# A fused attention and adapter kernel: one table fetched a tile earlier, the bias column made by TensorE, the last tile's quarters in another order

## The chip, the cores and the metric

The kernel runs on the 8 cores of one Trainium2 chip. The batch of 128 sequences (32 tokens of 512 channels each) is split among them, 16 sequences per core. The metric is the device time of the slowest core in microseconds (us), the median of several runs.

## What is computed

For each sequence, with x of 32 x 512:

```
a  = gelu((x * channel_mask)^T W_sess[session] + b_sess[session]) W2 + b2      # hidden size 64, per sequence
a  = a^T * time_mask                                                            # back to 32 x 512
q, k, v = a w_attn^T                                                            # 32 heads of 16, rope on q and k
y  = softmax(causal(q k^T / 4)) v + gate * softmax(q ak^T / sqrt(512)) av       # ak, av: 10 adapter rows through w_attn
x1 = x + y w_proj^T
y2 = x1 W_lora[adapter]^T                                                       # one of 8 tables of 512 x 512, per sequence
z  = round((round(y2 / s_in) * s_in) (w_ffn * w_scale)^T + bias) / s_out)       # integers
out = x1 + z
```

## The kernel before

Each core has its 16 sequences in 4 tiles (`TILES`) of 4 sequences (`BPT`), so that a tile has 128 rows. One program per engine is written out by hand, with semaphores between them (`done(engine, name, t)` waits until step `name` of tile t is done; `so_far` is the same for a half of the last tile). Matrix products in three passes take a high and a low part of each operand (`ath` and `atl` are the high and low part of the transposed activations a, `wqk`, `wv`, `wp`, `wf` the weights).

**Start.** TensorE runs nine warm-up products (L520), chooses the session weights (L526, L533 for the session bias), then `hidden(0)` (L281), five filling products (L537), `condition(0)` (L298), three filling products and `turn_a(0)` (L313). Between the last two products VectorE adds the bias b2 and applies the time mask (`a_out`, L784). The bias is a column of 128 partitions, `b2col`. ScalarE's queue loads it in four DMAs (L596), 32 values to 32 partitions each, one copy for each sequence of a tile, after the constants, the session bias and two loads of W2, and ahead of the adapter rows (`ad`).

**Tables.** Each sequence n needs one table of 1 MB (`table(n)`), fetched by GpSimd with an indirect DMA (L1022). Tables 0 to 11 go to five slots of the tile `lora`, table n to slot n % 5; tables 12 to 15 have their own place (`late`). Tile t uses tables 4t to 4t + 3 in `adapt(t)` (L489). In loop step t, which does the attention of tile t and the adapter and forward product of tile t - 1, GpSimd waits until `adapt(t - 1)` is done and the prefix weights of tile t are turned, and then fetches the next tables: 5 to 8 in step 1, 9 to 11 in step 2. Tables 12 and 13 are fetched after the query and key product of the last tile, 14 and 15 after table 11. After the fetches of a step GpSimd adds the output bias of tile t - 1 (L1010), ScalarE rounds (L672), VectorE adds x1 (L927) and SyncE stores.

**Last tile.** It works in two column halves (`parts(3)` is 2). TensorE turns x1 (L476), makes y2 for half 0 and half 1 (`adapt(3)`, L489), then turns both quantised halves (`turn_q(3)`, L500) and makes the forward product for output half 0 (from input half 0, then input half 1) and output half 1 (`feed_forward(3)`, L513). VectorE quantises a half as soon as its y2 is done (L912), and after both halves makes their low parts (`q_low`, L918); ScalarE makes the high parts (`q_high`, L668). VectorE alone finishes each output half in four linked steps (L936 to L939: scale, bias, round, add x1), and SyncE stores each half (L267).

Of the kernel before, what the change touches and what calls it, by code (L numbers as in the profile page):

```python
# [30 lines left out]
LATE = 4  # L31
VW = HD + 1
# [51 lines left out]
def build(nc, x, ints_d, w_sess, b_sess, w2, b2, w_qkv, w_proj, ad_t, gating, w_lora, w_ffn, bias, w_scale, in_scale, out_scale,  # L84
# [6 lines left out]
    with ExitStack() as es:  # L91
# [28 lines left out]
        ath, atl = sb("ath", [P, TILES, KC, P], F32R), sb("atl", [P, TILES, KC, P], F32R)  # L120
# [41 lines left out]
        with ExitStack() as early:  # L162
            se = lambda name, shape, dt=F32: early.enter_context(nc.sbuf_tensor("s_" + name, shape, dt))
            wsess, wbd = se("wsess", [P, 2, HID]), se("wbd", [P, TILES, 2, HID])
            places, inside_1 = se("places", [P, CH]), se("inside_1", [P, CH])
        inside = [work[:, :], inside_1[:, :], o[0][:, :], o[1][:, :]]
# [3 lines left out]
        names = ("rows_ready places_ready lens_ready inside_ready onehot_ready selected w_chosen w_placed warm_ready zeroed v_zeroed ones_placed hbias_done hbias_ready h_done gelu_done a_done a_out a_turned "  # L170
# [4 lines left out]
                 "z_done scaled biased rounded out_done steps").split()  # L175
# [6 lines left out]
        lora_in = [sem(f"lora_in_{s}") for s in range(SLOTS)]  # L182
        late_in = [sem(f"late_in_{s}") for s in range(LATE)]

        def table(n):

            if n >= BATCH - LATE:
                return late[:, n - (BATCH - LATE), :]
            return lora[:, n % SLOTS, :]

        def arrival(n):

            if n >= BATCH - LATE:
                return late_in[n - (BATCH - LATE)], 16
            return lora_in[n % SLOTS], 16 * (n // SLOTS + 1)
# [16 lines left out]
        def columns(t, k):  # L212
            w = CH // parts(t)
            return slice(w * k, w * (k + 1))
# [57 lines left out]
        def _(pe):  # L272
# [43 lines left out]
            def product_in(t, third, c, first):  # L316
                for n, (a, b) in enumerate(passes):
                    if first and n == 1:
                        pe.wait_ge(S["lo_w"], c + 1)
                    if n == 2 and c == 0:  # L320
                        done(pe, "at_low", t)
                    w = wv[b][:, c, :] if third == B_V else wqk[b][:, c, third * CH:(third + 1) * CH]
                    m = pe.matmul(ps[:, third, :], (ath, atl)[a][:, t, c, :], w,  # L323
                                  start=(c == 0 and n == 0), stop=(c == KC - 1 and n == 2))
                return m
# [152 lines left out]

            def adapt(t):

                for b in range(BPT):
                    pe.wait_ge(*arrival(BPT * t + b))
                for k in range(parts(t)):
                    to = columns(t, k)
                    for h in range(parts(t)):
                        so_far(pe, "xt_kept", t, h)
                        for c in chunks(t, h):
                            for b in range(BPT):
                                m = pe.matmul(ps[rows_of(b), Y2[k], to], work[:, c * P + TOK * b:c * P + TOK * (b + 1)],  # L489
                                              table(BPT * t + b)[:, c * CH + to.start:c * CH + to.stop],  # L490
                                              start=(c == 0), stop=(c == KC - 1), skip_group_check=True)
                    m.then_inc(S["y2_done"], 1)

            def turn_q(t):
                if t == TILES - 1:
                    whole(pe, "x1_done", t)
                for k in range(parts(t)):
                    so_far(pe, "quant_done", t, k)
                    for c in chunks(t, k):
                        m = pe.transpose(ps[:, QT(t)[k], chunk(c)], o[t % 2][:, chunk(c)], ident)  # L500
                    m.then_inc(S["q_turned"], 1)

            def feed_forward(t):
                if t == 0:
                    pe.wait_ge(S["wf_low"], KC)
                whole(pe, "quant_done", t)
                for k in range(parts(t)):
                    to = columns(t, k)
                    for h in range(parts(t)):
                        for n, (a, b) in enumerate(passes):  # L510
                            so_far(pe, ("q_high", "q_low")[a], t, h)
                            for c in chunks(t, h):
                                m = pe.matmul(ps[:, Z[k], to], (qh, ql)[a][:, c, :], wf[b][:, c, to], start=(n == 0 and c == 0),  # L513
                                              stop=(n == 2 and c == KC - 1), skip_group_check=True)
                    m.then_inc(S["z_done"], 1)
# [25 lines left out]
            fill(FILL[0])  # L541
            condition(0)
# [42 lines left out]
            adapt(TILES - 1)  # L585
            turn_q(TILES - 1)
            feed_forward(TILES - 1)

        @block.scalar
        def _(act):  # L590
# [4 lines left out]
            for b in range(BPT):  # L595
                act.dma_start(b2col[rows_of(b), :], b2.rearrange("(p a) -> p a", a=1)).then_inc(b2_in, 16)  # L596
# [18 lines left out]
            def at_high(t):  # L615
                done(act, "a_turned", t)
                act.activation(flat_c(ath[:, t, :, :]), ps[:, B_AT[t], :], ACT.Copy).then_inc(S["at_high"], 1)  # L617
# [52 lines left out]
            def round_z(t):  # L670
                done(act, "biased", t)
                act.activation(o[t % 2][:, :], o[t % 2][:, :], ACT.Copy, bias=MAGIC).then_inc(S["rounded"], 1)  # L672
# [50 lines left out]
            q_high(TILES - 1)  # L723

        @block.vector
        def _(dve):
# [11 lines left out]
            def setup():  # L738
                dve.memset(warm[:, :], 0.0).then_inc(S["warm_ready"], 1)
                dve.memset(w2bd[0:HID, TOK:HID], 0.0)  # L740
# [37 lines left out]
            def a_out(t):  # L778
                if t >= 2:
                    done(dve, "a_turned", t - 2)  # L780
                done(dve, "a_done", t)
                dve.wait_ge(b2_in, 16 * BPT)
                dve.wait_ge(S["inside_ready"], t + 1)
                dve.scalar_tensor_tensor(am[t % 2][:, :], ps[:, B_A[t], :], b2col[:, 0:1], inside[t], ALU.add,  # L784
                                         ALU.mult).then_inc(S["a_out"], 1)

            def at_low(t):
                done(dve, "at_high", t)
                dve.tensor_tensor(flat_c(atl[:, t, :, :]), ps[:, B_AT[t], :], flat_c(ath[:, t, :, :]).bitcast(F32),
                                  ALU.subtract).then_inc(S["at_low"], 1)  # L790
# [138 lines left out]
            def finish_last():  # L929

                t = TILES - 1
                for k in range(parts(t)):
                    to = columns(t, k)
                    z = o[t % 2][:, to]
                    so_far(dve, "z_done", t, k)
                    link(dve.tensor_tensor(z, ps[:, Z[k], to], ws[:, to], ALU.mult))  # L936
                    link(dve.tensor_tensor(z, z, bi[:, to], ALU.add))
                    link(dve.tensor_scalar(z, z, MAGIC, -MAGIC, ALU.add, ALU.add))
                    dve.tensor_tensor(z, z, x1[:, t, to], ALU.add).then_inc(S["out_done"], 1)  # L939
# [59 lines left out]
        def _(pool):  # L999
# [8 lines left out]
            def add_bias(t):  # L1008
                done(pool, "scaled", t)
                pool.tensor_tensor(o[t % 2][:, :], o[t % 2][:, :], bi[:, :], ALU.add).then_inc(S["biased"], 1)  # L1010
# [39 lines left out]
            for t in range(1, TILES):  # L1050
# [18 lines left out]
                add_bias(t - 1)  # L1069

# [34 lines left out]
```

## Time and profile before

| | us |
|---|---|
| median of 3 runs (lowest, highest) | 139.81 (139.23, 140.33) |
| the profiled run | 139.1 |
| its longest span (core 2) | 136.9 |
| its shortest span (core 6) | 131.3 |
| TensorE busy on core 2 | 123.4 (90% of the span) |
| VectorE, ScalarE, GpSimd busy on core 2 | 86.0, 54.9, 46.8 |

The span of a core runs from its first to its last instruction. The time of the run is longer than the longest span by what lies around it, 2.2 us here. Rows give an operation's start within the span of its core. "PEld" is TensorE loading weights.

### The profile page before, as it was taken

Reading aid. Unit: us, or ns where it says so; the run is one execution under the profiler, and the core shown is the slowest. Engines: PE = TensorE matmul, PEld = TensorE weight load, DVE = VectorE, ACT = ScalarE, POOL = GpSimd, SP = SyncE. Lnnn points to the kernel's source line nnn. Section 1 sums busy time; section 2 is a strip of 40 time slices with the busy share of each in tenths; the row PEclk is TensorE's granted clock in tenths of the full one; section 3 lists DMA queues with packets and bytes.
Section 4 is the critical chain, followed back from the end, with each engine's and each line's share of the span. In section 5 each row is a group of like instructions: output and inputs, shape, how many; then the busy total and the mean of one; then the engine's idle time right before and its main releaser. Section 6 shows DMA issues by size and latency. Waiting matters only on the chain.

```text
span 136.9 us, 2937 instructions; the slowest of 8 cores (131.3 to 136.9 us)
## 1 busy us (share of the span) xinstructions
PE 123.4 (90%) x1227; PEld 85.8 (63%) x1227; DVE 86.0 (63%) x163; ACT 54.9 (40%) x89; POOL 46.8 (34%) x44
## 2 busy tenths in 40 slices
PE   6993899998999969999999999999999888799980
PEld 2630375544885757887398688837887536696570
DVE  2750774889949982887995398735437835243373
ACT  0270480599813667320729114071811662204100
POOL 7493005067697700002427600480881020021000
PEclk9999599999999999999999999999999999999999
DMA  2787980999999940000006999599799997001002
GB/s 38 239 212 228 316 298 12 274 193 338 274 381 362 311 178 5 5 0 0 0 5 194 314 287 335 184 280 268 204 290 273 306 386 213 5 5 51 28 5 77
DMA packets 8093, 25.22 MB, mean 184 GB/s; under 512 B 2440, under 2 KB 2832, under 8 KB 6032
## 3 DMA queue, kind: packets, MB, share of 16 engines
q0 software_dynamic: 2304, 16.78, 39.9%
q1 hardware_dynamic: 4736, 8.19, 19.1%
q10 hardware_dynamic: 1040, 0.06, 0.5%
q8 instruction: 10, 0.16, 0.5%
q14 instruction: 3, 0.02, 0.0%
HBM read 23.98 MB, written 1.05 MB: 183 GB/s over the span
## 4 chain that ended last, share of the span: by engine, by line
PE 69%; DMA 9%; DVE 6%; issue 5%; POOL 5%; ACT 3%; DVEq 0%; ACTq 0%; POOLq 0%
PE ps L323 21%; PE ps L489 11%; DMA s_lora<-in_w_lora,s_lora_rows 9%; PE ps L465 6%; PE ps L513 5%; PE ps L281 3%; PE ps L520 3%; PE ps L446 2%; PE ps L406 2%; PE ps L298 2%; PE ps L436 2%; POOL s_wp_lo L1018 2%; PE ps L425 2%; PE ps L415 2%; PE ps L526 2%
## 5 line engine op out<-in xcount | busy, mean ns | idle before, releaser
L1022 POOL DMA_INDIRECT s_lora<-in_w_lora,s_lora_rows x12 | 12.1, 1008 | 21.4 <-DMA s_lora<-in_w_qkv 10.2
L624 ACT ACTIVATE s_vbd<-ps 32x512 f32<-32x512 f32 x14 | 8.5, 606 | 15.7 <-PE ps L323 15.5
L323 PE MATMUL ps<-s_wqk_hi,s_ath 128*128 128x512 f32 x32 | 13.3, 415 | 0.0
L323 PE MATMUL ps<-s_wqk_lo,s_ath 128*128 128x512 f32 x32 | 12.6, 395 | 0.0
L323 PE MATMUL ps<-s_wqk_hi,s_atl 128*128 128x512 f32 x32 | 12.6, 395 | 0.0
L489 PE MATMUL ps<-s_lora,s_work 128*32 128x512 f32 x96 | 10.9, 595 | 1.3 <-DMA s_lora<-in_w_lora,s_lora_rows 1.3
L1006 POOL TENSOR_TENSOR s_pa<-s_pa,s_sma 128x320 f32<-128x320 f32 x4 | 3.5, 872 | 22.5 <-DVE s_sma L876 22.4
L323 PEld LDWEIGHTS ps<-s_wqk_hi,s_ath 128*128 128x128 f32 x32 | 6.1, 191 | 4.3 <-issue 3.1
L905 DVE TENSOR_TENSOR s_x<-s_x,ps 128x512 f32<-128x512 f32 (+1 forms) x5 | 2.9, 580 | 8.3 <-PE ps L465 8.3
L829 DVE TENSOR_TENSOR s_kbd<-ps,s_cst 128x512 f32<-128x512 f32 x8 | 5.2, 687 | 4.7 <-PE ps L323 4.7
L489 PEld LDWEIGHTS ps<-s_lora,s_work 128*32 128x32 f32 x96 | 3.0, 109 | 7.7 <-issue 7.7
L1022 POOL DMA_INDIRECT s_late<-in_w_lora,s_lora_rows x4 | 3.8, 942 | 10.3 <-PE ps L323 9.4
L323 PEld LDWEIGHTS ps<-s_wqk_hi,s_atl 128*128 128x128 f32 x32 | 6.0, 188 | 1.4
L323 PEld LDWEIGHTS ps<-s_wqk_lo,s_ath 128*128 128x128 f32 x32 | 6.1, 192 | 1.2
L1014 POOL TENSOR_TENSOR s_wv_lo<-s_lora,s_wv_hi 128x512 fp32r<-128x512 f32 x4 | 5.0, 1274 | 4.9 <-ACT s_wv_hi L605 4.9
L323 PE MATMUL ps<-s_wv_hi,s_ath 128*128 128x512 f32 x16 | 6.5, 407 | 0.0
L652 ACT ACTIVATE s_paT<-ps 80x512 f32<-80x512 f32 x4 | 2.4, 594 | 10.3 <-PE ps L425 10.3
L617 ACT ACTIVATE s_ath<-ps 128x512 fp32r<-128x512 f32 x4 | 2.4, 593 | 10.0 <-PE ps L313 10.0
L1010 POOL TENSOR_TENSOR s_o_even<-s_o_even,s_bi 128x512 f32<-128x512 f32 x2 | 2.6, 1288 | 11.1 <-DVE s_o_even L923 11.1
L882 DVE STREAM_TRANSPOSE s_pT<-s_pr 128x512 f32<-128x512 f32 x8 | 5.5, 701 | 1.3 <-ACT s_pr L643 1.3
L323 PE MATMUL ps<-s_wv_lo,s_ath 128*128 128x512 f32 x16 | 6.3, 396 | 0.0
L323 PE MATMUL ps<-s_wv_hi,s_atl 128*128 128x512 f32 x16 | 6.3, 395 | 0.0
(153 smaller groups left out, 300.3 us busy)
## 6 DMA issues: line engine op xcount, KB each, us to landing
s_lora<-in_w_qkv SPq DMA_DIRECT2D x4, 512.0 KB, 9.3
s_x<-in_x SPq DMA_DIRECT2D x4, 256.0 KB, 10.8
s_lora<-in_w_qkv SPq DMA_DIRECT2D x1, 1024.0 KB, 14.7
s_wp_raw<-in_w_proj SPq DMA_DIRECT2D x1, 1024.0 KB, 7.2
s_wf_raw<-in_w_ffn SPq DMA_DIRECT2D x1, 1024.0 KB
out_rows<-s_o_even SPq DMA_DIRECT2D x2, 256.0 KB
s_ws<-in_w_scale SPq DMA_DIRECT2D x1, 256.0 KB, 16.8
s_bi<-in_bias SPq DMA_DIRECT2D x1, 256.0 KB, 24.6
```

What stands on the lines that cost most here:

```text
L281: m = pe.matmul(ps[:, B_H[t][j], :], wbd[r, t, :, :].rearrange("p a h -> p (a h)"), x1[r, t, :], start=True, stop=True)
L323: m = pe.matmul(ps[:, third, :], (ath, atl)[a][:, t, c, :], w, start=(c == 0 and n == 0), stop=(c == KC - 1 and n == 2))
L465: m = pe.matmul(ps[:, PROJ[k], columns(t, k)], (yh, yl)[a][:, c, :], wp[b][:, c, columns(t, k)], start=(n == 0 and c == 0), stop=(n == 2 a ...
L489: m = pe.matmul(ps[rows_of(b), Y2[k], to], work[:, c * P + TOK * b:c * P + TOK * (b + 1)], table(BPT * t + b)[:, c * CH + to.start:c * CH ...
L513: m = pe.matmul(ps[:, Z[k], to], (qh, ql)[a][:, c, :], wf[b][:, c, to], start=(n == 0 and c == 0), stop=(n == 2 and c == KC - 1), skip_gro ...
L520: pe.matmul(ps[:, B_V, :], warm[:, 0:P], warm[:, :], start=True, stop=True)
L624: m = act.activation(vbd[r, :, b, 0:HD], ps[r, B_V, :].rearrange("p (h d) -> p h d", d=HD), ACT.Copy)
L829: dve.tensor_tensor(heads(rot)[:, :, :, lo:lo + half], heads(ps[:, B_Q:B_K + 1, :])[:, :, :, hi:hi + half], table("sin")[:, :, :, lo:lo + ...
L882: dve.transpose(pT[:, k, :, :].rearrange("p h q -> p (h q)"), pr[:, k, :, :].rearrange("p h q -> p (h q)")).then_inc(S["tr_done"], 1)
L1006: pool.tensor_tensor(pa[:, :, :], pa[:, :, :], sma[:, :].unsqueeze(2).broadcast_to([P, HEADS, AD]), ALU.mult).then_inc(S["norma_done"], 1)
L1014: pool.tensor_tensor(wv[1][:, c, :], wq_raw[:, c, 2 * CH:], wv[0][:, c, :].bitcast(F32), ALU.subtract).then_inc(S["v_low"], 1)
L1022: pool.indirect_dma_start(table(n), None, lora_src, bass.IndirectOffsetOnAxis(ap=lora_rows[:, n:n + 1].bitcast(U32), axis=0)).then_inc(arr ...
```

## The change

Three parts.

The tables get fixed homes (`HOMES`). Table 9 goes to a new place, `extra`, which lies over the transposed activations of tiles 0 and 1 (`at_first`, so `ath` and `atl` are split in two pairs). It is fetched in step 1, after table 8 and after a wait for the values product of tile 1. Step 2 fetches only tables 10 and 11, to slots 4 and 0.

The bias is loaded as one row of 128 values in one DMA of ScalarE's queue. TensorE multiplies it with a single 1 (set by VectorE) after the five filling products and ahead of `condition(0)`; VectorE copies the column to `b2col` ahead of `a_out(0)`.

In the last tile the order on TensorE becomes: y2 of half 0; y2 of half 1 without its last chunk; transposes of quantised half 0; the last chunk of y2's half 1; output half 0 from input half 0; transposes of half 1; output half 1 from input half 0; output half 0 from input half 1; output half 1 from input half 1. The first output half is scaled on VectorE, gets its bias on GpSimd, is rounded on ScalarE and finished on VectorE between the round and the last addition of the second half.

```diff
+HOMES = (0, 1, 2, 3, 4, 0, 1, 2, 3, SLOTS, 4, 0)
...
-        ath, atl = sb("ath", [P, TILES, KC, P], F32R), sb("atl", [P, TILES, KC, P], F32R)
+        with ExitStack() as early:
+            extra = early.enter_context(nc.sbuf_tensor("s_extra", [P, KC * CH], F32))
+        at_first = [sb("ath_first", [P, 2, KC, P], F32R), sb("atl_first", [P, 2, KC, P], F32R)]
+        at_later = [sb("ath_later", [P, 2, KC, P], F32R), sb("atl_later", [P, 2, KC, P], F32R)]
...
-            return lora[:, n % SLOTS, :]
+            return extra[:, :] if HOMES[n] == SLOTS else lora[:, HOMES[n], :]
...
+            def adapt_part(t, k, cs):
+                to = columns(t, k)
+                for c in cs:
+                    so_far(pe, "xt_kept", t, c * parts(t) // KC)
+                    for b in range(BPT):
+                        m = pe.matmul(ps[rows_of(b), Y2[k], to], work[:, c * P + TOK * b:c * P + TOK * (b + 1)],
+                                      table(BPT * t + b)[:, c * CH + to.start:c * CH + to.stop],
+                                      start=(c == 0), stop=(c == KC - 1), skip_group_check=True)
+                if c == KC - 1:
+                    m.then_inc(S["y2_done"], 1)
...
+            def forward_part(t, k, h):
+                to = columns(t, k)
+                for n, (a, b) in enumerate(passes):
+                    so_far(pe, ("q_high", "q_low")[a], t, h)
+                    for c in chunks(t, h):
+                        m = pe.matmul(ps[:, Z[k], to], (qh, ql)[a][:, c, :], wf[b][:, c, to], start=(n == 0 and c == 0),
+                                      stop=(n == 2 and c == KC - 1), skip_group_check=True)
+                if h == parts(t) - 1:
+                    m.then_inc(S["z_done"], 1)
...
+            def finish_tile():
...
+                adapt_part(t, 0, range(KC))
+                adapt_part(t, 1, range(KC - 1))
+                whole(pe, "x1_done", t)
+                turn_q(t, 0)
+                adapt_part(t, 1, range(KC - 1, KC))
+                forward_part(t, 0, 0)
+                turn_q(t, 1)
+                forward_part(t, 1, 0)
+                forward_part(t, 0, 1)
+                forward_part(t, 1, 1)
...
+            def spread_bias():
+
+                pe.wait_ge(b2_in, 16)
+                pe.wait_ge(S["one_ready"], 1)
+                pe.matmul(ps[:, B_S + 1, 0:1], b2row[:, :], one[:, :], start=True, stop=True).then_inc(S["column_done"], 1)
...
             fill(FILL[0])
+            spread_bias()
             condition(0)
...
-            for b in range(BPT):
-                act.dma_start(b2col[rows_of(b), :], b2.rearrange("(p a) -> p a", a=1)).then_inc(b2_in, 16)
+            act.dma_start(b2row[:, :], b2.rearrange("(a p) -> a p", a=1).to_broadcast([BPT, TOK])).then_inc(b2_in, 16)
...
+            round_z(TILES - 1, columns(TILES - 1, 0))
...
+                if t == 0:
+                    dve.wait_ge(S["column_done"], 1)
+                    dve.tensor_copy(b2col[:, :], ps[:, B_S + 1, 0:1]).then_inc(S["column_ready"], 1)
                 done(dve, "a_done", t)
-                dve.wait_ge(b2_in, 16 * BPT)
+                dve.wait_ge(S["column_ready"], 1)
...
+                so_far(dve, "z_done", t, 0)
+                dve.tensor_tensor(z[:, first], ps[:, Z[0], first], ws[:, first], ALU.mult).then_inc(S["scaled"], 1)
+                so_far(dve, "z_done", t, 1)
+                link(dve.tensor_tensor(z[:, second], ps[:, Z[1], second], ws[:, second], ALU.mult))
+                link(dve.tensor_tensor(z[:, second], z[:, second], bi[:, second], ALU.add))
+                dve.tensor_scalar(z[:, second], z[:, second], MAGIC, -MAGIC, ALU.add, ALU.add).then_inc(S["last_rounded"], 1)
+                done(dve, "rounded", t)
+                dve.scalar_tensor_tensor(z[:, first], z[:, first], -MAGIC, x1[:, t, first], ALU.add, ALU.add).then_inc(S["out_done"], 1)
+                dve.wait_ge(S["last_rounded"], 1)
+                dve.tensor_tensor(z[:, second], z[:, second], x1[:, t, second], ALU.add).then_inc(S["out_done"], 1)
...
-                    for n in range(SLOTS + BPT * (t - 1), min(SLOTS + BPT * t, BATCH - LATE)):
+                    for n in ((5, 6, 7, 8, 9), (10, 11))[t - 1]:
+                        if n == 9:
+                            done(pool, "v_done", 1)
                         fetch_lora(n)
...
+            add_bias(TILES - 1, columns(TILES - 1, 0))
```

## Rows read from the trace of the kernel before

**Rows 1.** spans and mean granted clock of the cores

```profile
core 0: 136.8 us, clock 0.999
...
core 2: 136.9 us, clock 0.988
core 3: 135.8 us, clock 1.000
...
core 6: 131.3 us, clock 0.992
```

**Rows 2.** TensorE's waits on cores 0, 2, 3: us in total, times, longest

```profile
PE ps L489 <- DMA s_lora<-in_w_lora,s_lora_rows: 2.6, 1, 2.6
...
PE ps L313 <- DVE s_am_even L784: 2.9, 1, 2.9
PE ps L489 <- DMA s_lora<-in_w_lora,s_lora_rows: 1.3, 1, 1.3
...
PE ps L489 <- DMA s_lora<-in_w_lora,s_lora_rows: 1.2, 1, 1.2
```

**Rows 3.** timeline, core 2: start, us, what, idle before and its releaser

```profile
3.00 2.25 ACTq L596 DMA_DIRECT2D s_b2col<-in_b  x4
...
8.11 1.25 PE L537 MATMUL ps<-s_warm 128*128 128x512 bf16 x5
...
13.53 0.75 DVE L784 SCALAR_TENSOR_TENSOR s_am_even<-ps,s_b2col,s_work 128x512 f32<-128x512 f32 x1 [4.84 <-issue]
```

**Rows 4.** the source line of the column's loads, core 2: issue to landing

```profile
DMA to landing us min/median/max: 6.0/7.5/8.7
```

**Rows 5.** TensorE in a stretch, core 2: busy, PEclk, DMA share, GB/s

```profile
14.00:18.00 4.00, 3.66 (x10) 0.57 0.99 326
```

**Rows 6.** timeline, core 0, the same stretch

```profile
6.73 0.60 PE L533 MATMUL ps<-s_onehot,s_bs 8*128 8x16 f32 x2
...
11.18 2.31 PE L537 MATMUL ps<-s_warm 128*128 128x512 bf16 x5
...
14.68 0.75 DVE L784 SCALAR_TENSOR_TENSOR s_am_even<-ps,s_b2col,s_work 128x512 f32<-128x512 f32 x1 [4.12 <-PE ps L298]
```

**Rows 7.** chain of work that ended last, core 2

```profile
98.20 11.72 DMA s_lora<-in_w_lora,s_lora_rows
```

**Rows 8.** the page, core 2: DMA engines in 40 slices

```profile
DMA  2787980999999940000006999599799997001002
GB/s 38 239 212 228 316 298 12 274 193 338 274 381 362 311 178 5 5 0 0 0 5 194 314 287 335 184 280 268 204 290 273 306 386 213 5 5 51 28 5 77
```

**Rows 9.** timeline, core 2, the last tile

```profile
125.11 3.66 PE L489 MATMUL ps<-s_late,s_work 128*32 128x256 f32 x64
...
128.69 0.20 PEld L500 LDWEIGHTS ps<-s_cst,s_o_odd 128*128 128x128 f32 x2 [0.41 <-issue]
...
128.83 0.48 DVE L912 TENSOR_SCALAR s_o_odd<-ps,s_sc 128x256 f32<-128x256 f32 x1 [0.79 <-PE ps L489]
...
129.72 0.97 DVE L918 SCALAR_TENSOR_TENSOR s_ql<-ps,s_qh 128x256 fp32r<-128x256 f32 x2 [0.40 <-ACT s_qh L668]
...
129.76 0.47 PE L513 MATMUL ps<-s_wf_hi,s_qh 128*128 128x256 f32 x2
...
132.43 0.40 PE L513 MATMUL ps<-s_wf_hi,s_ql 128*128 128x256 f32 x2
...
133.04 0.42 DVE L936 TENSOR_TENSOR s_o_odd<-ps,s_ws 128x256 f32<-128x256 f32 x1
...
134.28 0.43 DVE L939 TENSOR_TENSOR s_o_odd<-s_o_odd,s_x 128x256 f32<-128x256 f32 x1
```

**Rows 10.** timeline, core 2, around the fetches

```profile
76.59 1.29 POOL L1010 TENSOR_TENSOR s_o_even<-s_o_even,s_bi 128x512 f32<-128x512 f32 x1 [0.40 <-DVE s_o_even L923]
...
93.20 1.13 PE L436 MATMUL ps<-s_vbd,s_pT 128*32 128x68 f32 x64
...
98.20 1.02 POOL L1022 DMA_INDIRECT s_lora<-in_w_lora,s_lora_rows  x1 [0.30 <-issue]
```

More of the change, by code:

```diff
@@ L165, in build @@
             places, inside_1 = se("places", [P, CH]), se("inside_1", [P, CH])
+            b2row, one = se("b2row", [1, P]), se("one", [1, 1])
         inside = [work[:, :], inside_1[:, :], o[0][:, :], o[1][:, :]]
@@ L174, in build @@
                  "rsum_done y_normed yt_done y_high y_low proj_done x1_done xt_done xt_kept y2_done quant_done q_turned q_high q_low "
-                 "z_done scaled biased rounded out_done steps").split()
+                 "z_done scaled biased rounded last_rounded out_done steps").split()
         S = {n: sem(n) for n in names}
@@ L181, in build @@
         out_stored = [sem("out_stored_even"), sem("out_stored_odd")]
-        lora_in = [sem(f"lora_in_{s}") for s in range(SLOTS)]
+        lora_in = [sem(f"lora_in_{s}") for s in range(SLOTS + 1)]
         late_in = [sem(f"late_in_{s}") for s in range(LATE)]
@@ L194, in arrival @@
                 return late_in[n - (BATCH - LATE)], 16
-            return lora_in[n % SLOTS], 16 * (n // SLOTS + 1)
+            return lora_in[HOMES[n]], 16 * HOMES[:n + 1].count(HOMES[n])
         def done(eng, name, t, of=1):
@@ L322, in product_in @@
                     w = wv[b][:, c, :] if third == B_V else wqk[b][:, c, third * CH:(third + 1) * CH]
-                    m = pe.matmul(ps[:, third, :], (ath, atl)[a][:, t, c, :], w,
+                    m = pe.matmul(ps[:, third, :], at(a, t)[:, c, :], w,
                                   start=(c == 0 and n == 0), stop=(c == KC - 1 and n == 2))
@@ L482, in adapt, with turn_q @@
                     pe.wait_ge(*arrival(BPT * t + b))
[L483 to L487, printed above, removed]
-                            for b in range(BPT):
[L489 to L501, printed above, removed]
+                adapt_part(t, 0, range(KC))
+            def turn_q(t, k=0):
+                so_far(pe, "quant_done", t, k)
+                for c in chunks(t, k):
+                    m = pe.transpose(ps[:, QT(t)[k], chunk(c)], o[t % 2][:, chunk(c)], ident)
+                m.then_inc(S["q_turned"], 1)
+            def forward_part(t, k, h):
[7 more added lines that the diff above has]
+                    m.then_inc(S["z_done"], 1)
             def feed_forward(t):
@@ L505, in feed_forward @@
                     pe.wait_ge(S["wf_low"], KC)
[L506 to L515, printed above, removed]
+                done(pe, "quant_done", t)
+                forward_part(t, 0, 0)
+            def finish_tile():
+                t = TILES - 1
+                for b in range(BPT):
+                    pe.wait_ge(*arrival(BPT * t + b))
+                adapt_part(t, 0, range(KC))
+                adapt_part(t, 1, range(KC - 1))
+                whole(pe, "x1_done", t)
+                turn_q(t, 0)
+                adapt_part(t, 1, range(KC - 1, KC))
+                forward_part(t, 0, 0)
+                turn_q(t, 1)
+                forward_part(t, 1, 0)
+                forward_part(t, 0, 1)
+                forward_part(t, 1, 1)
             pe.wait_ge(S["warm_ready"], 1)
@@ L584, in _ @@
             turn_x(TILES - 1)
-            adapt(TILES - 1)
-            turn_q(TILES - 1)
-            feed_forward(TILES - 1)
+            finish_tile()
         @block.scalar
@@ L668, in q_high, with round_z @@
                     act.activation(flat_c(qh[:, :, :])[:, columns(t, k)], ps[:, QT(t)[k], columns(t, k)], ACT.Copy, bias=-MAGIC).then_inc(S["q_high"], 1)
-            def round_z(t):
+            def round_z(t, to=slice(0, CH)):
                 done(act, "biased", t)
-                act.activation(o[t % 2][:, :], o[t % 2][:, :], ACT.Copy, bias=MAGIC).then_inc(S["rounded"], 1)
+                act.activation(o[t % 2][:, to], o[t % 2][:, to], ACT.Copy, bias=MAGIC).then_inc(S["rounded"], 1)
             act.wait_ge(S["warm_ready"], 1)
@@ L739, in setup @@
                 dve.memset(warm[:, :], 0.0).then_inc(S["warm_ready"], 1)
+                dve.memset(one[:, :], 1.0).then_inc(S["one_ready"], 1)
                 dve.memset(w2bd[0:HID, TOK:HID], 0.0)
@@ L931, in finish_last @@
                 t = TILES - 1
[L932 to L939, printed above, removed]
+                first, second = columns(t, 0), columns(t, 1)
+                z = o[t % 2]
+                so_far(dve, "z_done", t, 0)
[8 more added lines that the diff above has]
+                dve.tensor_tensor(z[:, second], z[:, second], x1[:, t, second], ALU.add).then_inc(S["out_done"], 1)
             setup()
@@ L1006, in normalise_prefix, with add_bias @@
                 pool.tensor_tensor(pa[:, :, :], pa[:, :, :], sma[:, :].unsqueeze(2).broadcast_to([P, HEADS, AD]), ALU.mult).then_inc(S["norma_done"], 1)
-            def add_bias(t):
+            def add_bias(t, to=slice(0, CH)):
                 done(pool, "scaled", t)
-                pool.tensor_tensor(o[t % 2][:, :], o[t % 2][:, :], bi[:, :], ALU.add).then_inc(S["biased"], 1)
+                pool.tensor_tensor(o[t % 2][:, to], o[t % 2][:, to], bi[:, to], ALU.add).then_inc(S["biased"], 1)
             def wv_low(c):
```

8 lines of the change are left out of this document (4 added, 4 removed).

## Prediction

> **What bounds the kernel now.** I read the spans of the cores first, because the time is that of the slowest core. In [rows 1] four cores stand for the eight: core 2 (136.9 us), core 0 (136.8) and core 3 (135.8) are slow for different reasons, and core 6 (131.3) shows what the same program needs when nothing gets in its way. The run took 139.1 us, 2.2 more than its longest span, and I keep these 2.2 around every sum. The median of the three runs is 139.8, 0.7 above the profiled one.
>
> Then the waits of TensorE on the slow cores, because it is busy for 90% of the span. Only two are large [rows 2]. Core 2 stood 2.9 us ahead of the first transposes (L313), until VectorE had added the bias column (L784). Cores 0, 2 and 3 stood 2.6, 1.3 and 1.2 us ahead of a table product (L489), until a fetched table had landed.
>
> Then the start, row by row. On core 2 the first L784 begins at 13.53 and no instruction released it [rows 3]. The column's four DMAs are issued from 3.00 on and take up to 8.7 us to land [rows 3, 4]. The four issues take 2.25 us together, so the last one is issued near 4.7 and lands at about 13.4: the column is what L784 waited for. After that stand the granted clock is 0.57 from 14 to 18 us [rows 5], so a good part of that stretch ran at 1.2 instead of 2.4 GHz. On core 0 the same L784 begins at 14.68, but there it is released by its own product (L298) [rows 6]. The five filling products ahead of it took 2.31 us, against 1.25 on core 2 [rows 3, 6]. That is the ratio of 1.2 to 2.4 GHz, although the core's mean granted clock reads 0.999. I call such a core cold. Core 3 is another. A cold core is about 3 us late without any wait for the column.
>
> **The tables.** Table 11, the last one for tile 2, is issued by GpSimd at 98.20 and needs 11.72 us, until 109.92 [rows 7]; TensorE stands for it. The activity of the DMA engines over the span (40 slices of 3.4 us) falls to 5 tenths in slice 25 (85.6 to 89.0) and to 7 in slice 28 (95.8 to 99.2), and is full around them [rows 8]. So about 0.5 + 0.3 slices, 2.7 us, are free just ahead of the tables that are late.
>
> Part by part now.
>
> **A, table 9 goes earlier.** The same sixteen tables are moved. Table 9 was the first of three fetched after tile 1's table product. It becomes the fifth of the batch before that and fills the gap in slice 25. It adds no work ahead of tables 5 to 8. Its wait for tile 1's values costs nothing, since that product stands ahead of tile 0's table product in TensorE's order and GpSimd has already waited for the latter. Tables 10 and 11 then have one table less ahead of them, and one issue less (1.02 us and 0.30 between them [rows 10]). I expect table 11 to land 2 to 4 us earlier. That covers 1.3 on core 2 and 1.2 on core 3 with room, and 2.6 on core 0 likely. Behind the fifth issue GpSimd holds the bias addition of tile 0, now at 76.59 [rows 10]. It moves by up to 1.3 us, and with it the rounding, the output of tile 0 and the softmax work that VectorE has queued behind that. TensorE needs the weights of tile 2 only at 93.20 [rows 10]. Even if VectorE is 1.3 us late, nobody waits. If that cover were gone, it would cost at most those 1.3. Gain: all of the waits, 1.2 to 2.6 us on the cold cores. What is late next is nothing in [rows 2], so TensorE's own work takes over.
>
> **B, the bias column from a row.** Four DMAs become one. It takes the place of the first of the four in ScalarE's queue, so it should land when the first one lands today: 3.00 plus the minimum of 6.0, about 9.0 us [rows 3, 4]. The added one-column product is in no trace. The nearest row is the product L533 (two records), 0.60 us on a cold core [rows 6]. The copy of the column on VectorE runs under the product that follows, and the memset of one element stands under a wait for input data: both nothing, and 0.2 us if uncovered. On core 2 L784 would begin just after its product, so the 2.9 us go and with them the fall of the clock. The clock can give back at most (1 - 0.57) x 4 = 1.7 us [rows 5]; I take 1.3, as the stretch has the transposes in it too. On a cold core there is no wait to remove, and TensorE's order there is fills, new product, L298. So the new product lies on the path. Its cost is between nothing (if it slips into the time between fill and L298) and 0.6; I take 0.4.
>
> One rule bears on the landing. The Trainium skill (DMA: Bandwidth & Descriptors, Why a DMA increments its semaphore by 16 and not by 1) says that each engine's last descriptor raises the semaphore only after every earlier write of that engine has landed, so a small row can be as late as the large loads beside it. The 6.0 us that four bytes per partition need in [rows 4] agree with that. By that rule the row could land as late as its neighbours do, which is the last rival below.
>
> **C, the last tile.** Before, the quarters of the forward product began after both transposes. The second half of y2 was quantised from 128.83, VectorE formed the low part of both halves from 129.72 in 0.97 us, and the 24 products ran from 129.76 to their last pair at 132.43, 0.118 us each [rows 9]. VectorE's second output chain began at 133.04 and its last addition at 134.28 [rows 9]. In the new order the first transposes stand inside the last table product. The second half of y2 is complete later by their own time (0.2 to 0.44 us) and by the gaps around them: the weight load ahead of L500 stood 0.41 us after the last one of L489 [rows 9]. I take 0.5 in all, so VectorE quantises the second half from about 129.3 to 129.8 and forms the first low part from 129.8 to 130.3. TensorE has run four products by then and stands at the fifth, which needs that low part. Transposes of the second half are queued behind it. From 130.3 it has 20 products (2.36 us) and the transposes (0.2 to 0.4) to go: the last one issues at 132.9 to 133.1, against 132.55 today (132.43 and one of 0.118). So the product ends 0.3 to 0.5 later. Today VectorE comes to the second chain 0.2 after the last product is done (132.43 + 0.40), which absorbs some: 0.3 remains. Then the chain. The first half of the output passes VectorE (scale), GpSimd (bias, some 0.7 us, half of 1.29 at half the width [rows 10]), ScalarE (round) and VectorE again. That last step stands inside the second half's chain, ahead of its last addition, and costs 0.3 to 0.4, as the additions of that width do (0.43 with their fixed part [rows 9]). The three steps taken off VectorE were already hidden. Sum: +0.6 us. At the low end, with no gap around the transposes and the extra step in the shadow of a linked one, -0.1; at the high end, with both gaps at 0.41 and a stand for the rounded half, +1.2. The two final stores come closer together; I cost that at nothing, since the first still leaves SyncE before the second is ready.
>
> A rule speaks on that part. The Trainium skill (TensorEngine Tiling (Array Packing), Key Properties) says that changing the tiling mode, not just the tile, drains TensorE. L489 uses a 128x32 tiling and L500 the full array, and the 0.41 us gap agrees. By that rule the new order pays for two changes more than the old, which is the upper half of my range; without it the sum would be +0.3.
>
> **The sum, core by core.** Core 0: 136.8 - 2.6 + 0.4 + 0.6 = 135.2. Core 3: 135.8 - 1.2 + 0.4 + 0.6 = 135.6. Core 2: 136.9 - 2.9 - 1.3 - 1.3 + 0.2 + 0.6 = 132.2. Core 6: 131.3 + 0.2 + 0.6, about 132. The slowest is a cold core at 135.6, and with 2.2 around it the time is 137.8 us. That is 1.3 under the profiled run and 2.0 under the median.
>
> **Rivals.**
> First, the forecast case with the runs' scatter: the median stands 0.7 above the profile. If that belongs to cold cores and not to waits, it stays, and the time is 138.4 to 139.2.
> Second, the tail is free or better (+0.6 becomes 0 or -0.1): 137.1. Against it is the extra VectorE step, which has no cover.
> Third, the table wait stays. Tables 9, 12, 13, 10 and 11 are the same bytes, and if the loads of all cores together are what limits them, the gaps are closed on one core by another's traffic. Then core 0 keeps its 2.6: 136.8 + 0.4 + 0.6 + 2.2 = 140.0. For it: the rate in full slices swings between 204 and 386 GB/s. Against it: the gap is free on this core.
> Fourth, no core is cold: 132.2 + 2.2 = 134.4. Two cold cores of eight in the one trace make that rare. The Trainium skill (TensorE: Matmul & The Clock Gate, Part 1) calls the cold start variable from run to run, and the two kinds of core here agree.
> Fifth, slower: the row lands late, and now TensorE itself stands, with the product L298 and all transposes behind it. Today the column may land at 13.4 on a cold core and cost nothing. From there on each microsecond of landing is one of time. At the landing of the column's last DMA on core 2 (13.4) it costs nothing. From 17.5 on, with the clock falling as on core 2 (up to 1.7 more), it gives 137.8 + 4.1 = 141.9 and beyond. Nothing in [rows 4] goes that far.
>
> **Chances.** The forecast 0.44, the scatter case 0.19, the free tail 0.13, the table wait that stays 0.14, no cold core 0.05, the late row 0.05. A measurement of this kernel can tell about 1% from no change, 1.4 us. Under 138.4 lie the forecast, the free tail and no cold core: 0.62. Between 138.4 and 141.2 the scatter and the table wait: 0.33. Above: 0.05. The range leaves out the two last cases and the upper half of the third: 136.4 to 139.5.
>
> **What the changed profile would show.** Right: no wait of L489 for a table on any core; L784 released by L298 on each core and no granted clock near 0.5 after it; cold cores at the end of the list, still 3 us behind; the last tile's products ending 0.3 to 0.5 later from the start of its table product; one more VectorE step ahead of the last addition. Wrong: a DMA as releaser of the new product; the table wait above 0.5 us; the end after the last tile's table product shorter than today's 9.6 us (125.11 to the end of the addition at 134.71).

## The result and the profile after

| | before | after |
|---|---|---|
| median of 20 runs each, us | 139.61 (138.46 to 143.53) | 139.21 (136.44 to 140.89) |
| ratio, 95% interval | | 0.9874 [0.9833, 0.9915] |
| profiled execution, us | 139.1 | 139.39, longest span 137.3 |

The ratio leaves out runs more than 1.5% above the kernel's fastest or with one half of the chip slower than the other at a lower TensorE clock, and so it rests on 5 of the 20 runs of the changed kernel (136.44 to 138.45 us); the medians of all runs lie only 0.3% apart. By the ratio the change is worth 1.3%, and the forecast was 137.8 against 139.8, or 1.4%. The forecast's microseconds missed the median by 1.4, and the profile shows what the forecast did not have.

Spans and clocks, to be held against [rows 1]:

```profile
core 0: 133.9 us, clock 0.974
core 1: 137.3 us, clock 0.978
core 2: 135.2 us, clock 0.973
core 3: 133.4 us, clock 0.970
...
core 6: 132.2 us, clock 0.982
```

Every core now reads 0.97 to 0.98. Before, seven of the eight read 0.992 or more. In all 20 runs of the changed kernel most cores read so; for the kernel before, only the clocks of the earlier profile are on record, so it is not known whether it ran at the lower clock beside them. The windows of core 1 (TensorE's busy time, granted clock, DMA share, GB/s) show where it goes:

```profile
85.00:90.00 5.00, 5.00 (x26) 1.00 0.98 366
90.00:95.00 5.00, 5.00 (x92) 0.83 0.98 313
95.00:100.00 5.00, 5.00 (x50) 0.81 0.87 277
...
105.00:110.00 5.00, 5.00 (x88) 0.98 0.98 326
```

TensorE is busy throughout, yet its granted clock is 0.81 for some 15 us, a mean between its two levels of 1.2 and 2.4 GHz. Nothing in the forecast had this. The first question was therefore whether the change causes it.

TensorE's waits on core 2, the core that had two of the waits in [rows 2]:

```profile
PE ps L543 <- DVE s_warm L767: 1.2, 1, 1.2
PE ps L562 <- DMA s_b2row<-in_b: 1.0, 1, 1.0
PE ps L304 <- issue: 0.9, 1, 0.9
PE ps L471 <- ACT s_yh L684: 0.8, 1, 0.8
```

The 2.9 us for the column are gone, and no core has a wait of the table product (L490 now) for a table. New is a wait for the row's DMA ahead of the added product (L562): 1.0 us here and on core 5, 0.5 on cores 3 and 7.

The start on core 1, a cold core (the fills L566 took 2.31 us, as in [rows 6]):

```profile
11.21 2.31 PE L566 MATMUL ps<-s_warm 128*128 128x512 bf16 x5
...
13.45 0.58 PE L562 MATMUL ps<-s_one,s_b2row 1*128 1x1 f32 x2
...
13.96 1.08 PE L304 MATMUL ps<-s_g_even,s_w2bd 128*64 128x512 f32 x4
14.07 0.16 DVE L812 COPY s_b2col<-ps 128x1 f32<-128x1 f32 x1 [3.48 <-PE ps L562]
...
15.09 0.75 DVE L816 SCALAR_TENSOR_TENSOR s_am_even<-ps,s_b2col,s_work 128x512 f32<-128x512 f32 x1 [0.86 <-PE ps L304]
```

The added product stands between the fills and L304 (L298 before). The biased addition begins at 15.09, against 14.68 in [rows 6]. It is released by L304, and the copy L812 is long done.

The last tile on core 1, for [rows 9]:

```profile
125.04 3.23 PE L490 MATMUL ps<-s_late,s_work 128*32 128x256 f32 x56
...
128.20 0.20 PEld L505 LDWEIGHTS ps<-s_cst,s_o_odd 128*128 128x128 f32 x2 [0.41 <-issue]
...
128.57 0.16 PEld L490 LDWEIGHTS ps<-s_late,s_work 128*32 128x32 f32 x8 [0.17 <-issue]
...
129.28 0.48 DVE L944 TENSOR_SCALAR s_o_odd<-ps,s_sc 128x256 f32<-128x256 f32 x1 [1.68 <-PE ps L490]
...
130.15 0.51 PE L513 MATMUL ps<-s_wf_hi,s_ql 128*128 128x256 f32 x2 [0.24 <-DVE s_ql L950]
...
132.63 0.40 PE L513 MATMUL ps<-s_wf_hi,s_ql 128*128 128x256 f32 x2
...
133.06 0.42 DVE L969 TENSOR_TENSOR s_o_odd<-ps,s_ws 128x256 f32<-128x256 f32 x1 [0.28 <-PE ps L513]
...
133.98 0.29 DVE L971 TENSOR_SCALAR s_o_odd<-s_o_odd 128x256 f32<-128x256 f32 x1
134.19 0.42 DVE L973 SCALAR_TENSOR_TENSOR s_o_odd<-s_o_odd,s_x 128x256 f32<-128x256 f32 x1
134.53 0.42 DVE L975 TENSOR_TENSOR s_o_odd<-s_o_odd,s_x 128x256 f32<-128x256 f32 x1
```

The predicted shape is there: transposes (L505) inside the table product, TensorE standing 0.24 us for the low part, and one more VectorE step (L973) ahead of the last addition. From the table product to the end it is 9.91 us (125.04 to 134.95), against 9.60 in [rows 9] (125.11 to 134.71).

A measure used below is the distance between the starts of the four tiles' table products, on each core. Before, tile 1's to tile 2's took 18.99 us on core 1, which did not wait, and 21.63 on core 0, which waited 2.6. Now it is 21.0 to 21.2 on cores 0 to 3 without any wait. On these cores the low clock took about as much as the removed waits gave back.

### The profile page after: what moved, and what is told of

It reads as the page before. It is cut to its first block, busy times and chain, and to the rows that moved or that the text cites. A ratio compares the mean times of both kernels' runs of the same rounds, so it can differ in the third digit from the quotient of the medians.

```text
span 137.3 us, 2940 instructions; the slowest of 8 cores (132.2 to 137.3 us)
## 1 busy us (share of the span) xinstructions
PE 128.7 (94%) x1229; PEld 89.0 (65%) x1229; DVE 87.1 (63%) x163; ACT 55.3 (40%) x90; POOL 48.0 (35%) x45
## 3 DMA queue, kind: packets, MB, share of 16 engines
HBM read 23.98 MB, written 1.05 MB: 182 GB/s over the span
## 4 chain that ended last, share of the span: by engine, by line
PE 85%; DVE 5%; POOL 4%; ACT 2%; issue 2%; DVEq 0%; ACTq 0%
PE ps L329 23%; PE ps L490 11%; PE ps L471 9%; PE ps L513 8%; PE ps L412 3%; PE ps L452 3%; PE ps L287 3%; PE ps L543 3%; PE ps L549 3%; PE ps L421 2%; PE ps L304 2%; PE ps L442 2%; PE ps L393 2%; POOL s_wp_lo L1054 2%; PE ps L431 2%
## 5 line engine op out<-in xcount | busy, mean ns | idle before, releaser
L490 PE MATMUL ps<-s_lora,s_work 128*32 128x512 f32 x88 | 11.6, 628 | 0.0
L490 PEld LDWEIGHTS ps<-s_lora,s_work 128*32 128x32 f32 x88 | 2.9, 113 | 6.8 <-issue 6.8
L329 PE MATMUL ps<-s_wqk_hi,s_ath_first 128*128 128x512 f32 x16 | 6.6, 412 | 0.0
L329 PE MATMUL ps<-s_wqk_hi,s_ath_later 128*128 128x512 f32 x16 | 6.5, 406 | 0.0
L329 PE MATMUL ps<-s_wqk_lo,s_ath_first 128*128 128x512 f32 x16 | 6.4, 400 | 0.0
L329 PE MATMUL ps<-s_wqk_hi,s_atl_later 128*128 128x512 f32 x16 | 6.3, 395 | 0.0
L329 PE MATMUL ps<-s_wqk_lo,s_ath_later 128*128 128x512 f32 x16 | 6.3, 393 | 0.0
L329 PE MATMUL ps<-s_wqk_hi,s_atl_first 128*128 128x512 f32 x16 | 6.3, 392 | 0.0
L1038 POOL TENSOR_TENSOR s_kbd<-s_kbd 128x512 f32<-128x512 f32 x3 | 4.8, 1614 | 3.8 <-DVE s_kbd L863 3.8
L689 ACT ACTIVATE s_work<-ps 128x512 f32<-128x512 f32 (+1 forms) x5 | 2.6, 513 | 8.8 <-PE ps L482 8.8
L883 DVE TENSOR_REDUCE s_mx<-ps 128x16 f32<-128x512 f32 x8 | 5.5, 683 | 0.9 <-PE ps L412 0.9
L442 PEld LDWEIGHTS ps<-s_vbd,s_pT 128*32 128x32 f32 x256 | 4.4, 113 | 2.1 <-issue 1.8
```

Source lines behind the costliest of these rows:

```text
L329: m = pe.matmul(ps[:, third, :], at(a, t)[:, c, :], w, start=(c == 0 and n == 0), stop=(c == KC - 1 and n == 2))
L442: m = pe.matmul(ps[rows_of(j), B_S + k, BPT * VW * i:BPT * VW * (i + 1)], pT[:, k, HPG * j + i, :], vbd[:, HPG * (2 * j + k) + i, :, :].re ...
L883: dve.tensor_reduce(mx[:, k, :], s[k], AX.X, ALU.max).then_inc(S["max_done"], 1)
L1038: pool.tensor_tensor(qk[:, 0, :], qk[:, 0, :], rot[:, 0, :], ALU.add).then_inc(S["rope_q"], 1)
```

## Experiments

The theories to be told apart: the low clock comes with one of the three edits (above all with table 9, which fills a pause of the DMA engines while TensorE is busy), or it belongs to the chip (or the hour), whatever the kernel; and the gain comes from the tables, from the column, or from both. Each group below ran on one chip, with its own runs of the kernel before.

### Each edit alone, and the first two together

Kernel before: median 139.5 us.

**The tables alone.** Edit: the parts of the diff with `HOMES`, `s_extra`, the split of `ath` and `atl`, and the order of fetches.

```
-for n in range(SLOTS + BPT * (t - 1), min(SLOTS + BPT * t, BATCH - LATE)):
+for n in ((5, 6, 7, 8, 9), (10, 11))[t - 1]:
+    if n == 9:
+        done(pool, "v_done", 1)
```

> Table 9 earlier, nothing else changed. Theory 1 (the fetch of table 9 fills the gap in the DMA engines' work, and with TensorE fully busy beside it the granted clock falls): the wait for a table ahead of tile 2's table product is gone on all cores, but the granted clock reads about 0.8 for some 14 us between 88 and 106 us on most cores, and the step from tile 1's to tile 2's table product takes 20.2 to 21.2 us where 19.0 is possible; time 0 to 1 us under the kernel before. Theory 2 (the fall comes from the start, which no longer stands for the bias column): no fall here, the step takes 19.0 us on all cores, time 1.2 to 2 us under before. Theory 3 (the fall belongs to the chip or the execution, not to the change): it is in the kernel before on this chip too.

Measured: 136.51 us, ratio 0.9785 [0.9748, 0.9823]. No core waits for a table, and the step from tile 1 to tile 2 is 18.98 to 19.04 us on all eight. In the windows of core 1 the clock stays at 1.00 under the same load as above:

```profile
95.00:100.00 5.00, 5.00 (x23) 3.81 (x21) 2.10 (x4) 2.21 (x4) 3.30 (x3) 1.00 0.85 295
100.00:105.00 5.00, 5.00 (x89) 4.11 (x89) 4.57 (x8) 1.28 (x3) 0.00 (x0) 1.00 1.02 324
```

The earlier table does not bring the low clock. It carries the gain, more of it than the whole change shows. (Only one core was cold in this profile, core 5; its span of 134.2 was the longest.)

The pause of the DMA engines that the forecast saw in slices 25 and 28 of [rows 8] is filled (slices count from 0, as in the forecast; core 5):

```profile
DMA  1799974989999930000000899999979994001002
```

**The bias column alone.**

```
-for b in range(BPT):
-    act.dma_start(b2col[rows_of(b), :], b2.rearrange("(p a) -> p a", a=1)).then_inc(b2_in, 16)
+act.dma_start(b2row[:, :], b2.rearrange("(a p) -> a p", a=1).to_broadcast([BPT, TOK])).then_inc(b2_in, 16)
...
+spread_bias()
```

> The bias column from a row, nothing else changed. Theory 1: the first a_out begins at 10.8 to 12.4 us on cores that start at the full rate and 15.1 on cold ones (0.3 later than before), the table wait stays at 0.5 to 2.6 us, no fall of the granted clock between 88 and 106 us, time within 1 us of the kernel before, as cold cores set it. Theory 2: the clock falls to about 0.8 for some 14 us near 90 us on most cores. Theory 3: it falls in the kernel before as well.

Measured: 140.3 us, ratio 1.002 [0.9944, 1.0095]. The table waits remain, 1.9 to 3.2 us on four cores. Core 2, which was not cold, was the longest. Its wait and its windows:

```profile
PE ps L490 <- DMA s_lora<-in_w_lora,s_lora_rows: 3.2, 1, 3.2
```

```profile
105.00:110.00 5.00, 2.64 (x12) 1.00 0.95 287
110.00:115.00 5.00, 4.20 (x28) 0.66 0.91 368
115.00:120.00 5.00, 4.60 (x97) 1.00 0.00 2
```

After the stand the clock falls to a mean of 0.66 over 5 us. The step from tile 2 to tile 3 is 15.40 us instead of 13.97. So this wait cost 3.2 and then 1.4 more. Another 2.2 us of this core's span are a stand at L299 near 31 us that nothing in the profile released.

**The last tile alone.** Edit: `finish_tile`, `finish_last`, `round_z` and `add_bias` of the diff.

```
-adapt(TILES - 1)
-turn_q(TILES - 1)
-feed_forward(TILES - 1)
+finish_tile()
```

> The last tile's new order, nothing else changed. All theories: from the start of the last table product to the end of VectorE's last instruction 9.9 us against 9.6, so 0.3 us slower, which the time of the run hardly shows. Theory 3 alone expects a fall of the granted clock near 90 us.

Measured: 139.18 us, ratio 1.0009 [0.9965, 1.0052]. From the last table product to the end 9.86 to 9.91 us on all cores, against 9.59 to 9.61: it costs 0.28. Table waits up to 2.2 us remain, and on core 1 one of 2.0 is followed by a step of 15.67 instead of 13.97.

**Tables and column, old last tile.**

> Tables and bias row of the change, the last tile as before. Time 0.3 us under the changed kernel by the tail (9.6 us in place of 9.9). Theories 1 and 2: the granted clock falls near 90 us as in the changed kernel.

Measured: 137.07 us, six runs, from which no interval came. No table wait, the step 18.98 to 19.04, the end 9.60. The cold cores 0, 1 and 5 begin the biased addition at 14.98 to 15.38. In one run all spans were 130.2 to 132.2, and it took 134.34 us: that is the time of the forecast's fourth rival (no cold core, 134.4), though this run has no profile that would show the cold cores gone. The row makes core 3 stand 1.8 us, and after it the clock falls:

```profile
PE ps L545 <- DMA s_b2row<-in_b: 1.8, 1, 1.8
```

### The change again, and what its first two parts rest on

Another chip. Kernel before: median 139.0 us.

**The changed kernel, unaltered.**

> The changed kernel once more, beside the kernel before on this chip. Theory 3 (the granted clock of 0.8 near 90 to 105 us belongs to the chip of that day): no such fall here, clocks of 0.99 to 1.00 on most cores, the step between tile 1's and tile 2's table product 19.0 us, time 136.8 to 137.4, 1.5 to 2% under the kernel before, as for the kernel with the parts A and B plus 0.3 for the tail. Theory 4 (all three parts together cause it): the fall is here on all cores, time near 139.

Measured: 137.19 us, ratio 0.9873 [0.9813, 0.9933]. Spans and clocks:

```profile
core 0: 130.9 us, clock 1.000
core 1: 136.0 us, clock 1.000
...
core 4: 135.3 us, clock 0.992
core 5: 135.2 us, clock 0.991
```

The low clock is gone, the step from tile 1 to 2 is 18.98 to 19.00 on all cores, and the ratio is the same as before. The three longest cores, 1, 4 and 5, are the cold ones. So the change alone does not make the low clock.

**Table 9 in its new place, but fetched late.** This parts the place in memory from the time of the fetch.

```
-for n in ((5, 6, 7, 8, 9), (10, 11))[t - 1]:
+for n in ((5, 6, 7, 8), (9, 10, 11))[t - 1]:
```

> The new homes of the tables, but table 9 fetched where it was, with tables 10 and 11. If the gain of the first part is the time of the fetch: the table wait of 0.4 to 3.2 us is back on most cores, and the time is that of the kernel before within 0.7%. If it were the place in memory: time near 136.5 and no wait.

Measured: 139.75 us, ratio 0.9982 [0.9934, 1.0029]. The waits are back. Core 0:

```profile
PE ps L494 <- DMA s_lora<-in_w_lora,s_lora_rows: 3.3, 1, 3.3
```

```profile
105.00:110.00 5.00, 2.18 (x10) 1.00 0.99 304
110.00:115.00 5.00, 4.49 (x28) 0.66 0.79 322
```

Core 6 waited 3.0 us. Both saw the clock fall, and the next step took 15.67 and 15.47 us instead of 13.97. The pause of the DMA engines is back too, in slices 25, 27 and 28 (core 6):

```profile
DMA  1767971899999800000005999695699992000102
```

The gain is the time of the fetch alone.

**Tables and column, the row's load moved from fourth to second in ScalarE's queue.**

```
 act.dma_start(bs8[:, :, :], b_sess).then_inc(bias_in, 16)
+act.dma_start(b2row[:, :], ...).then_inc(b2_in, 16)
 for a in range(2):
     act.dma_start(w2bd[...], w2).then_inc(w2_in, 16)
-act.dma_start(b2row[:, :], ...).then_inc(b2_in, 16)
```

> Tables and bias row as in the change, old tail, and the row's load second in ScalarE's queue instead of fourth. The new product waited for the row on three to four cores (0.4 to 1.8 us). If the row waits its turn behind the loads of W2, it now lands before 8 us and this wait is gone on every core; cold cores still set the end, so the time moves by less than 0.5 us from 137.1. If the row is late because of the loads of SyncE's queue beside it, the wait stays.

Measured: 137.55 us, ratio 0.9888 [0.9822, 0.9954]. No core stands for the row any more. But the loads of W2, now behind it in the queue, take longer to land (4.8 to 8.3 us from their issue, against 4.2 to 6.7 in the changed kernel on this chip), and core 3 stands for them instead:

```profile
PE ps L304 <- DMA s_w2bd<-in_w: 1.2, 1, 1.2
```

The end is still set by cold cores (1, 4 and 5, the biased addition at 15.09 to 15.34). The waits for the row were on other cores than the cold ones, so removing them gives nothing.

**The same with 12 warm-up products instead of 9.**

```
-WARM, FILL = 9, (5, 3)
+WARM, FILL = 12, (5, 3)
```

> As the kernel with the row's load first, with 12 warm-up products in place of 9. If cold cores are those whose first products ended too early to bring the rate up: fewer or no cores with the first a_out at about 15 us, all cores with it at 11.5 to 12.8 (the three products cost up to 1.3 us), time 134.5 to 136, 1 to 2 us under the other. If it doesn't help: two or three cold cores remain, now near 16, and the time is 1 us over the other.

Measured: 135.67 us, ratio 0.9709 [0.963, 0.9789], the fastest of all kernels here. No core is cold in its profile: the biased addition begins at 11.32 to 13.13. That one profile would prove little, since those of three kernels with 9 products (the last tile alone, table 9 late, TensorE's order alone) have no cold core either. But over the six runs of each, 2 of 48 spans are above 134 us here, and 16 of 48 with 9 products. Core 1 stands 1.8 us for the loads of W2. The longest span, 136.2 on core 3, has another reason:

```profile
29.33 1.16 PE L412 MATMUL ps<-s_kbd,s_qT 64*32 64x128 f32 x64 [0.40 <-DVE s_kbd L856]
33.18 1.27 PE L304 MATMUL ps<-s_g_even,s_w2bd 128*64 128x512 f32 x4 [2.69 <-issue]
```

TensorE stood 2.69 us and nothing in the profile released it. The clock then fell, to a mean of 0.62 from 33 to 37 us. The cause is open.

### The halves of the last tile, and the warm-up on the kernel before

A third chip. Kernel before: median 140.66 us, with clocks mostly of 0.95 to 0.98.

**TensorE's new order with the old output chain.**

> Of the last tile's change only TensorE's new order; VectorE finishes each half alone as before. If the cost of 0.29 us is split as the two traces read (products end 0.24 later, extra step 0.21), VectorE starts its second chain only when the first one's four steps (1.6 us) are done, which now begin at 7.3 us after the start of the last table product: from that start to VectorE's end about 10.5 us, against 9.6 before and 9.9 in the changed kernel. If the order were free: 9.6 to 9.7.

Measured: 139.51 us, one run. From the last table product to the end 10.56 to 10.58 us. The order makes both halves of the product complete shortly after one another, and on its own it costs 1.0.

**The new output chain with the old order.**

> Of the last tile's change only the finish: the first half's bias on GpSimd and rounding on ScalarE, TensorE's order as before. VectorE is free when the last product ends (7.7 us after the start of the last table product), so its second chain starts 0.14 earlier than before, and the extra step inside costs 0.21: 9.6 to 9.7 us in all, no gain. If the finish were the whole cost of 0.29: 9.9.

Measured: 139.03 and 142.71 us. The end took 9.57 to 9.65 us, as before: no gain and no cost. Only together do the two make 9.9. The windows of core 2 show the low clock in a kernel that has none of the moved tables:

```profile
90.00:95.00 5.00, 5.00 (x98) 0.84 0.93 357
95.00:100.00 5.00, 5.00 (x34) 0.81 0.40 110
100.00:105.00 5.00, 5.00 (x21) 0.81 1.01 329
```

The DMA share at 95 to 100 is 0.40 here and the clock 0.81 all the same, so a filled DMA pause is not its condition either. The kernel before has the same mean clocks in its 18 runs on this chip.

**The kernel before with 12 warm-up products.** The edit is that of the warm-up above, on the old kernel.

> The kernel before with 12 warm-up products in place of 9, nothing else. If cold cores set the end only together with the table wait: fewer cold cores, first a_out at 12 to 13.5 everywhere, the table wait (0.4 to 3.3 us, and over 3 with a fall of the clock behind it) stays, time 137 to 138.5, 0.5 to 1.5% under the kernel before. If cold cores are all that matters: 135 to 136. If not at all: within 0.5%.

Measured: 140.71 us, ratio 0.9947 [0.9907, 0.9986]. No core is cold (the biased addition at 11.6 to 13.23), but four cores wait 0.3, 0.3, 0.6 and 1.8 us for a table. Removing the cold start alone gives 0.5% by the ratio and nothing by the medians, on a chip with the low clock. With the tables and the column it is 2.9% against 1.1% without (0.9709 and 0.9888), on the other chip; the two were not compared on one.

## Why the prediction was right, and where it was not

The direction and the ratio were right (0.986 forecast, 0.9874 and 0.9873 measured), and so was the mechanism: the table waits go, and cold cores set the end. That the ratio fits so closely is in part luck. The forecast set a time built on one profile (139.1) against a median of three runs (139.8), it took too little for the tables and too much for the last tile, and it had no low clock.

In microseconds the forecast of 137.8 lies 0.6 above the 137.19 of the repeat and 1.4 below the result's median. The profile's excess over the repeat is the low clock: 21.19 - 18.98 = 2.2 us of core 1's span. The forecast for a cold core was a span of 135.6. With these 2.2 us it is 137.8, against 137.3 measured. Without them the repeat had 135.2, 135.3 and 136.0 on its cold cores; the one of 136.0 also had an unreleased stand of 0.6.

By parts, the tables alone took 136.51 us, tables and column 137.07, all three 137.19 (on another chip). So the tables are the whole gain, and the other two parts, alone or on top, never showed one.

- **Tables, right.** All waits of the table product are gone on all cores in all five kernels that fetch table 9 early, and back when it is fetched late; the pause of the DMA engines is filled and comes back with it. The result's profile alone would not have shown this, since its low clock gave the tables some 2 us more; the repeat and the tables alone show it at a clock of 1.00. The cover assumed for GpSimd's later bias addition held: the step has its undisturbed 18.98 to 19.04.
- **Tables, price of the wait too low.** The forecast took the wait at its length, 1.2 to 2.6 us. Waits of 3.3, 3.2, 3.0 and one of 2.0 were each followed by a fallen clock and a next step 1.4 to 1.7 longer. Six other waits of 2.0 to 2.8 were not. The forecast counted this only for the column's wait. The Trainium skill (TensorE: Matmul & The Clock Gate, Terms) describes a monitor that watches how busy TensorE is and gates its clock. The 0.66 after a table wait and the 0.57 of [rows 5] after the column's agree; the 0.81 of a stretch in which TensorE was busy throughout is not explained by that. The tables alone gave 3.0 us (139.5 to 136.51), where the sum had 1.2 to 2.6; how much of the rest is the clock was not measured by itself.
- **Column, right on the cold cores.** Forecast +0.4 there; L816 begins at 15.09 against 14.68, and at 14.99 to 15.21 in the repeat: 0.3 to 0.5. The product took 0.58 us, of which the path sees part.
- **Column, wrong on the others.** The forecast had the row landing near 9.0 us and nobody waiting for it. The product it releases began at 10.06 to 10.96 us on the four cores that stood for it, 0.5 to 1.05 late, and on core 3 of the tables-and-column kernel at 11.43, 1.8 late and with a falling clock. Moving the load ahead of the two weight loads in its queue removes all of it and makes those loads late instead, 1.2 us on one core. The place in the queue mattered, more than the forecast allowed when it gave the row the shortest landing of the old four loads. Whether the rule on late small descriptors that the forecast weighed has a part in it is not shown: the move also issued the row 1.2 us earlier.
- **Last tile, term mis-sized.** Forecast +0.6, measured +0.28 to +0.31. Of its pieces, in the repeat against the kernel before: the products end 0.24 later (forecast 0.3 to 0.5), but VectorE's second chain begins only 0.07 later, since before it was held by its own first chain. The added step and the unlinked pair cost 0.22 net (forecast 0.3 to 0.4): L971 to L973 is 0.21 and L973 to L975 0.33, against 0.32 from L938 to L939 in the old chain. The second load gap, back to the 32-column tiling, was 0.17 and not 0.41.
- **The rivals.** The table wait did not stay. (The forecast's 204 GB/s in its favour is the rate of slice 28, which was busy at 7 tenths and not full.) The late row came true in a mild form, on cores that had time. No cold core fits one run of one experiment, at the time forecast. The scatter case named the wrong cause, but its 138.4 to 139.2 comes close to the result's median of 139.21.
- **Missing.** The low clock for 15 us is in no term.

Open: what makes a core cold in one run and not in the next; what TensorE stands for in the unreleased gaps of 0.6 to 2.7 us near 29 to 34 us of the span, ahead of L304 (L299 in the column alone) or inside the query and key product of tile 1; what the low clock belongs to, the chip or the hour; and three single runs at 149 to 150 us (tables alone, tables and column, late table), in which two or four cores had clocks of 0.82 to 0.89.

## What to carry to other kernels

Before speeding up a late transfer, look for a slice in which the DMA engines idle earlier, and find memory for one transfer there: the time of the fetch was worth 2% (ratio 0.9785), its place nothing. The time of an eight-core program is that of its worst core, so read each core's steps from one landmark to the next, and remove the causes together: the warm-up was worth 0.5% while other cores still waited for tables, and 1.8% once they did not (on different chips, so the sizes compare only roughly). Price a stand of TensorE of 2 us or more with what the clock may take after it: 1.4 to 1.7 us more, after four of the ten table waits of that length. And measure the parts of a change singly: one of these three carried the gain.

## What was not expected of the hardware

- In the result's profile and in those of the third chip a stretch of full TensorE work near 90 to 105 us ran at a granted clock of 0.81 to 0.84 on the cores read, whether the tables were moved or not. In the experiments on the first and second chip the same stretch ran at 1.00. It costs about 2 us (steps of 20.2 to 21.2 instead of 19.0).
- The cold start does not show in the granted clock: core 1 of the repeat reads 1.000 and is 4 to 5 us longer than its neighbours.
- Going from 32-column to full tiling cost TensorE a load gap of 0.41 us, going back 0.17.
